# A two-layer gated cross-attention and mixture-of-experts kernel: norms, loads, query products and the bias reordered, with products on a zero tile in four places

## The edit

The maxima leave banks 4 and 5 (spare columns of banks 0 and 1). The second layer's keys are made right after the first's. The first batch's queries come in two halves in both layers, the second between the scores' quarters. A norm has ScalarE's logarithm and exponential as its first guess and one round, where it had three rounds from an integer guess; in layer 1 ScalarE writes most rows that GpSimd wrote. Loads are reordered and some moved from ScalarE's queue to the sync queue; `selin` is copied before GpSimd's norms. The bias is split in three bfloat16 parts. The third batch's results are added within layer 1's attention, the last batch's on ScalarE and GpSimd. Products on a zero tile stand at the start, ahead of layer 1's first turn and ahead of both expert stages.

```diff
-FILLS = 2 * NC3 + 1
+FILLS = 2 * NC3
...
+        turned = spare(0, 2, SPARE, P)
...
             sp.dma_start(scratch[:, 1232:1232 + B * KV], ctxT).then_inc(sem("ctx_in"), 16)
+            sp.dma_start(aw[:, 1, 1, :], attnw[:, 1, 1, :]).then_inc(sem("wk_in"), 16)
...
-            sp.dma_start(aw[:, 1], attnw[:, 1]).then_inc(sem("aw_in1"), 16)
+            sp.dma_start(rw[:, :, :], router).then_inc(sem("rw_in"), 16)
+            sp.dma_start(aw[:, 1, 2:4, :], attnw[:, 1, 2:4, :]).then_inc(sem("aw_in1"), 16)
+            sp.dma_start(aw[:, 1, 0, :], attnw[:, 1, 0, :]).then_inc(sem("aw_in1"), 16)
             for b in range(1, B):
                 load_x(b)
-            sp.dma_start(rw[:, :, :], router).then_inc(sem("rw_in"), 16)
+            sp.dma_start(selin, selects).then_inc(sem("sel_in"), 16)
             sp.dma_start(wox[:, :, 0:D], wo).then_inc(sem("wo_in"), 16)
-            sp.dma_start(selin, selects).then_inc(sem("sel_in"), 16)
...
-                sp.wait_ge(sem(f"qlo_ready{l}"), q_done(l, b))
+                sp.wait_ge(sem(f"qhi_ready{l}"), q_done(l, b))
...
-                for g in range(G):
-                    for part, src in enumerate((qhi, qhi, qlo)):
+                for part, src in enumerate((qhi, qhi, qlo)):
+                    if part == 2:
+                        sp.wait_ge(sem(f"qlo_ready{l}"), q_done(l, b))
+                    for g in range(G):
...
             spread_v(0)
+            spread_q(0, 1)
...
             spread_v(1)
-            spread_q(0, 1)
...
-                    if l == 0 and s == RING:
-                        sp.wait_ge(sem("kbias_in"), 16 * 2 * H)
-                        sp.dma_start(widei, maskT).then_inc(sem("maskT_in"), 16)
...
+                    sp.wait_ge(sem("kbias_in"), 16 * 2 * H)
+                    sp.dma_start(widei, maskT).then_inc(sem("maskT_in"), 16)
 
                     sp.wait_ge(sem("kaug_ready"), 1)
...
+            pool.wait_ge(sem("sel_in"), 16)
+            pool.tensor_copy(sel[:, :, :].rearrange("p g c -> p (g c)"), selin).then_inc(sem("sel_ready"), 1)
...
-            finish_norm(TPB, NT - TPB, "xn_pool")
-            apart("xn_pool", B - 1)
-
-            pool.wait_ge(sem("sel_in"), 16)
-            pool.tensor_copy(sel[:, :, :].rearrange("p g c -> p (g c)"), selin).then_inc(sem("sel_ready"), 1)
+            for b in range(1, B):
+                finish_norm(TPB * b, TPB, "xn_pool")
+                apart("xn_pool", b)
...
+                if l == 0:
+                    pool.wait_ge(sem("y_weighted0"), B)
+                    own = slice(TPB * (B - 1), NT)
+                    link(pool.tensor_tensor(X[:, own, :], X[:, own, :], Yin[:, 0, own, :], ALU.add))
+                    pool.tensor_tensor(X[:, own, :], X[:, own, :], Yin[:, 1, own, :], ALU.add).then_inc(sem("x_pool"), 1)
...
+            def first_seed(i, t0, n):
+
+                act.wait_ge(sem("fvar"), i + 1)
+                y, var = rstd[:, 0, t0:t0 + n], rstd[:, 1, t0:t0 + n]
+                act.activation(y, var, ACT.Ln, scale=-2.0).then_inc(sem("flog"), 1)
+                act.wait_ge(sem("flog"), i + 1)
+                act.activation(y, y, ACT.Exp, scale=-0.5).then_inc(sem("fseed"), 1)
+
+            def first_rows(i, t0, n, signal):
+
+                act.wait_ge(sem("fscale"), i + 1)
+                for t in range(t0, t0 + n):
+                    last = act.activation(XR[:, t, 0, 0:D], X[:, t, :], ACT.Identity, bias=rstd[:, 2, t:t + 1],
+                                          scale=rstd[:, 0, t:t + 1])
+                last.then_inc(sem(signal), 1)
...
+            def keep_awake(count, to):
+
+                blank = zeros[:, 0:D].bitcast(BF16)
+                for _ in range(count):
+                    pe.matmul(to[:, 0:2 * D], blank[:, 0:P], blank, start=True, stop=True)
...
+            def q_first(l, half, groups):
+                pe.wait_ge(sem(f"xt_ready{l}"), 1)
+                for g in groups:
+                    last = pe.matmul(q_half(slice(0, 96), l, half)[1][:, g, :], three(l, 0, g),
+                                     xnT[:, 0, W2Q * half:W2Q * half + W2Q], start=True, stop=True)
+                    if g == G - 1:
+                        last.then_inc(sem(f"q_ps{l}"), 1)
...
-                        last = pe.matmul(to, one[0:1, :], box[0:1, :], start=False, stop=True)
+                        last = pe.matmul(outs[:, i, :], one3[:, :], box3[:, :], start=False, stop=True)
...
             def attention(l):
                 if l == 0:
+                    pe.wait_ge(sem("zero_ready"), 1)
+                    keep_awake(20, bank(7))
+                    pe.wait_ge(sem("cst_in"), 16)
+                    pe.wait_ge(sem("ctx_in"), 16)
                     pe.wait_ge(sem("w3_ready"), 1)
                     k_product(0)
+                    pe.wait_ge(sem("w3_ready"), 2)
+                    k_product(1)
...
+                if l:
+                    pe.wait_ge(sem("x_done0"), 1)
+                    keep_awake(16, bank(3))
                 xn_turn(l, 0)
...
+                q_first(l, 1, (0, 1))
                 pe.wait_ge(sem(f"qlo_ready{l}"), 1)
-                for quarter in range(4):
-                    scores(l, 0, quarter)
+                scores(l, 0, 0)
+                scores(l, 0, 1)
+                q_first(l, 1, (2,))
+                scores(l, 0, 2)
+                q_first(l, 1, (3,))
+                scores(l, 0, 3)
...
                 pe.wait_ge(sem("soff_ready"), l + 1)
                 pe.wait_ge(sem(f"ew_in{l}"), 16)
+                pe.wait_ge(sem(f"xd_in{l}"), 16 * PAIRS)
+                keep_awake(16, bank(5))
...
-            for b in range(B):
-                combine(0, b)
-                if b == 0:
-                    dve.wait_ge(sem("x_done0"), 1)
-                    norm_x(1, 0, 1, True)
-            dve.wait_ge(sem("x_done0"), B)
-            norm_x(1, 1, 1, False)
+            combine(0, 0)
+            dve.wait_ge(sem("xd_in0"), 16 * PAIRS)
+            dve.wait_ge(sem("x_done0"), 1)
+            first_var(0, TPB)
+            first_scale(1, 0, TPB)
+            first_rows(0, 2)
+            combine(0, 1)
+            dve.wait_ge(sem("x_done0"), 2)
+            first_var(TPB, TPB)
+            first_scale(2, TPB, TPB)
```

More of the change, by code:

```diff
@@ L174, in build @@
         box = sb("box", [1, YW])
-        one = sb("one", [1, P])
+        boxs = sb("boxs", [1, 2, YW])
+        boxp = sb("boxp", [1, 3, YW], BF16)
         LA = sb("LA", [P, NT, E])
@@ L250, in bank, with spare @@
             return PS[:, 512 * n:512 * n + 512]
+        def spare(first, count, at, n):
+            return PS[:, 512 * first:512 * (first + count)].rearrange("p (b c) -> p b c", b=count)[:, :, at:at + n]
+        turned = spare(0, 2, SPARE, P)
+        ranks = bank(7)[:, 0:3 * E].rearrange("p (i e) -> p i e", e=E)
+        bases = bank(7)[:, 0:TPB * E].rearrange("p (i e) -> p i e", e=E)
+        outs = bank(7)[:, 0:2 * YW].rearrange("p (i y) -> p i y", i=2)
+        centred = bank(7)[:, 0:LAYERS * E]
+        routed = bank(7)[:, 0:(LAYERS + 1) * E]
         xd = nc.dram_tensor("xd", (E * REGION + E * P, ROW), F32, kind="Internal").ap()
@@ L277, in normalise, with k_banks, k_heads_of @@
                     link(last)
-        def k_banks(l):
-            return PS[:, 2048 * l:2048 * l + 2048].rearrange("p (g c) -> p g c", g=G)[:, :, 0:B * KV]
+        def k_banks(l, part=0):
+            if l == 0:
+                return PS[:, 0:2048].rearrange("p (g c) -> p g c", g=G)[:, :, 0:B * KV]
+            if part == 0:
+                return PS[:, 2048:3072].rearrange("p (b c) -> p b c", b=2)[:, :, 0:3 * KH].rearrange(
+                    "p b (i c) -> p b i c", c=KH)
+            return bank(6)[:, 0:2 * KH].rearrange("p (i c) -> p i c", c=KH)
+        def k_heads_of(rows, l, part=0):
+            if l == 0:
+                return KR[0][rows].rearrange("p (g c) -> p g c", g=G)
+            if part == 0:
+                return KR[1][rows, 0:6 * KH].rearrange("p (b i c) -> p b i c", b=2, c=KH)
+            return KR[1][rows, 6 * KH:8 * KH].rearrange("p (i c) -> p i c", c=KH)
         def k_heads(engine, l, j):
@@ L291, in q_done @@
         def q_done(l, b):
-            return b + 1 + l
+            return b + 2
         def q_half(rows, l, half):
-            n = Q >> l
-            ps = PS[rows, 2048 * half:2048 * half + 2048].rearrange("p (g c) -> p g c", g=G)[:, :, 0:n]
-            return qaug[rows, 0, :, n * half:n * half + n], ps
+            ps = PS[rows, 2048 * half:2048 * half + G * W2Q].rearrange("p (g c) -> p g c", g=G)
+            return qaug[rows, 0, :, W2Q * half:W2Q * half + W2Q], ps
         def rows_of(j):
@@ L387, in _ @@
             spread_v(0)
+            spread_q(0, 1)
+            sp.wait_ge(sem("boxp_ready"), 1)
+            for r in range(3):
+                sp.dma_start(box3[r:r + 1, :], boxp[0:1, r, :]).then_inc(sem("box3_in"), 16)
+            sp.wait_ge(sem("zero_ready"), 2)
```

(162 more changed lines are left out.)

230 lines of the change are left out of this document (138 added, 92 removed).

## The computation

```python
x = x + tanh(g_xattn[0]) * L0_xattn(layernorm(x), ctx, Wq, Wk, Wv, Wo, bo)      # softmax(q k / sqrt(8)) v, @ Wo.T + bo
x = x + tanh(g_ffn[0])   * L0_ffn(layernorm(x), router, w1, b1, w2, b2)         # sum over top 2 of p * (gelu(x w1 + b1) w2 + b2)
x = x + tanh(g_xattn[1]) * L1_xattn(layernorm(x), ctx, ctx, Wq, Wk, Wv, Wo, posq, posk, mask)
x = x + tanh(g_ffn[1])   * L1_ffn(layernorm(x), gate_w, w1, b1, w2, b2)
```

## Where the time went without the edit

| | |
|---|---|
| median of 3 runs | 510.62 us (509.57 to 511.87) |
| profiled execution: its time / its span | 515.51 / 513.7 us |

### Its profile

How to read it: one execution, slowest core, us unless ns; L and a number is a source line. 1 busy time by engine, 2 the same in 40 slices (tenths; PEclk the granted TensorE clock), 3 DMA queues, 4 the chain that set the end, 5 groups by cost and what they waited for, 6 DMA issues and landing times.

```text
span 513.7 us, 10438 instructions
## 1 busy us (share of the span) xinstructions
PE 377.1 (73%) x3114; PEld 306.9 (60%) x3114; DVE 315.6 (61%) x1112; ACT 184.7 (36%) x347; POOL 186.8 (36%) x223
## 2 busy tenths in 40 slices
PE   3565689899860979999907869898992199989850
PEld 2234556576640869888804656665761198989750
DVE  4671456657746447888638366676677266656535
ACT  3323446644422226432323224443453133223213
POOL 9165002223244135555411233322226234444440
PEclk9576889999985789999956789999996599999985
DMA  9930203030504476777465020413001457676708
GB/s 176 208 24 1 63 1 79 21 80 30 191 28 142 130 229 188 218 213 230 138 197 179 1 61 1 104 31 95 21 24 41 144 159 237 187 228 197 235 17 241
DMA packets 60088, 61.54 MB, mean 120 GB/s; under 512 B 19500, under 2 KB 44226, under 8 KB 59618
## 3 DMA queue, kind: packets, MB, share of 16 engines
q1 hardware_dynamic: 50832, 50.00, 35.3%
q0 software_dynamic: 4544, 8.44, 4.7%
q10 hardware_dynamic: 4658, 2.44, 3.0%
HBM read 44.97 MB, written 11.71 MB: 110 GB/s over the span
## 4 chain that ended last, share of the span: by engine, by line
PE 41%; SPq 18%; DMA 12%; DVE 9%; ACT 9%; issue 9%; POOL 1%; POOLq 0%; DVEq 0%; ACTq 0%
SPq L402 7%; PE PS L929 6%; PE PS L1091 5%; PE PS L910 4%; PE PS L1101 4%; PE PS L912 4%; SPq L410 4%; PE PS L872 4%; DMA arenaA<-in_w1b 3%; SPq L417 3%; SPq L371 3%; PE PS L996 2%; PE PS L839 2%; ACT XR L673 2%; DMA aw<-in_attnw 2%
## 5 line engine op out<-in xcount | busy, mean ns | idle before, releaser
L572 POOL DMA_INDIRECT yd<-arenaB,sidx x78 | 80.2, 1028 | 112.6 <-DVE arenaB L1463 104.5
L537 POOL DMA_INDIRECT xd<-XR,dest x64 | 62.3, 974 | 142.9 <-ACT XR L673 128.0
L1091 PE MATMUL PS<-arenaB,arenaA 128*128 128x128 f32 x624 | 88.4, 287 | 12.9 <-DMA arenaA<-in_w1b 9.5
L767 ACT ACTIVATE arenaB<-arenaB 128x512 f32<-128x512 f32 x78 | 49.0, 630 | 128.4 <-DVE arenaB L1448 123.3
L1091 PEld LDWEIGHTS PS<-arenaB,arenaA 128*128 128x128 f32 x624 | 79.9, 200 | 17.5 <-DVE arenaB L1441 9.7
L1448 DVE TENSOR_TENSOR arenaB<-PS,arenaA 128x512 f32<-128x512 f32 x78 | 53.9, 691 | 50.0 <-PE PS L1091 49.3
L1101 PE MATMUL PS<-W,arenaB 128*128 x624 | 84.1, 279 | 0.3 <-issue 0.2
L1205 DVE TENSOR_REDUCE mx<-PS 128x8 f32<-128x616 f32 x64 | 50.1, 798 | 54.8 <-PE PS L872 29.6
L1101 PEld LDWEIGHTS PS<-W,arenaB 128*128 128x128 f32 x624 | 76.5, 194 | 1.0 <-issue 0.7
L910 PE MATMUL PS<-qaug,kaug 128*103 128x256 f32 x192 | 60.0, 335 | 8.7 <-issue 5.3
L912 PE MATMUL PS<-NM,sel 128*103 128x256 f32 x192 | 52.9, 298 | 0.0
(11 more groups left out here) (167 smaller groups left out, 563.8 us busy)
## 6 DMA issues: line engine op xcount, KB each, us to landing
arenaA<-in_w1b SPq DMA_DIRECT2D x78, 322.0 KB, 3.3
arenaA<-xd SPq DMA_DIRECT2D x78, 64.5 KB, 2.9
qaug<-arenaA SPq DMA_DIRECT2D x72, 64.0 KB
W<-in_w SPq DMA_DIRECT2D x2, 2048.0 KB, 9.1
arenaA<-yd SPq DMA_DIRECT2D x16, 256.0 KB, 4.8
yd<-arenaB,sidx POOLq DMA_INDIRECT x78, 3.7
xd<-zeros ACTq DMA_DIRECT2D x2, 516.0 KB, 10.9
X<-in_x SPq DMA_DIRECT2D x4, 256.0 KB, 13.4
```

Source lines behind the costliest of these rows:

```text
L537: pool.indirect_dma_start(xd, bass.IndirectOffsetOnAxis(ap=dest[:, t, k:k + 1], axis=0), XR[:, t, k, :], None).then_inc(sem(f"xd_in{l}"), 16)
L572: pool.indirect_dma_start(yd[l], bass.IndirectOffsetOnAxis(ap=sidx[:, s:s + 1], axis=0), Yb[:, s % 4, :], None, bounds_check=TOPK * B * Q - 1,
L767: act.activation(ge[:, s % 4, :], hb[:, s % 2, :], ACT.Gelu_apprx_tanh)\
L1091: last = pe.matmul(bank(2 + s % 2)[:, P * n:P * n + P], WS[:, s % WRING, P * n:P * n + P], XT[:, s % 2, :], start=True, stop=True)
```

## Timing with the edit

Faster: a run takes 7.9% less time than it did.

The kernel after takes 471.73 us (468.42 to 473.62), beside 511.25 us (509.57 to 514.01) before: ratio 0.9215, 95% interval 0.9143 to 0.9287. Its profiled execution took 468.42 us with a span of 466.6 us, 47.1 us less than the span of before. Where these 47.1 us went is read from windows that end where the same work ends in both traces: the first product for the exponents of layer 0 (start), its last output product (units), the first turn of an expert's rows (routing), the last expert product (experts), then the same for layer 1, with the joint between the layers ahead of its units.

A forecast was written before the change was run, and what follows sets the result against it. TensorE was taken to bound most of both attention passes, and one long chain each the joints. Terms of 13.5, 5, 6, 5, 4 and 3 us sum to 36.5 us; less 4 returned, this gave 478 us, range 462 to 493.

The forecast's parts named there:

- Layer 1's units: In layer 1's attention, the spread of batch 1, issued piece by piece up to its landing at 306 us, can start earlier: 4 us.
- The bias: Layer 0's attention: two fp32 bias products cost 0.84 us a unit; in bfloat16 most goes, 5 us over eight units.
- The start: Before layer 0's first exponents: 6 us for the weight load, 3 for halved query products, 4.5 for a wait; 13.5 us.
- The wait of 4.86 us: First exponents' products of layer 0 wait, supposedly for the selector copy behind GpSimd's norms; copying it first gives 4.5 us.
- the load of the second layer's weights: At the kernel's start, one load of 10.87 us holds up the first batch's turn; splitting the weights gives 6 us.
- The mask's load: Start of the experts: the transposed mask's load precedes a weight load landing 5.94 us after issue; moving it ahead gives 6 us.
- The joint: Between the layers: 6.57 us of query products are halved and two rounds of the root dropped, 5 us.
- The zero products: In the joints between attention passes: products on zeros lift TensorE's clock, 3 us.
- The return of 4 us: Whole kernel: new waits, copies moved onto ScalarE and products that only wait elsewhere give back 4 us of the gain.

## Looking back

### Why the prediction was right in sum and wrong in its parts

Forecast were 478 us, 462 to 493, and faster; 471.73 us were measured. The main cause of the gain is TensorE's time in the attention units: of the 47.1 us between the two profiled spans the units of both layers gave 28.8 us and the start 14.3. The largest single part that was shown is that layer 1's queries are made earlier: with them late again, and the position loads behind them, its units took 13.5 us more and the kernel 484.5 us.

- **Layer 1's units, the step that failed most.** Predicted were 4 us for an earlier spread of batch 1's queries; the units became 16.9 us shorter. With the queries of layer 1's later batches made at their old places and the position loads behind them, these units took 100.3 us in place of 86.8, and TensorE waited 7.1 us for the loads. With the position loads alone put back they took 86.3 us, so the early queries carry it. The prediction read only the wait of batch 1, and the view of before had two more in the units of layer 1, without a named cause:

```profile
PE PS L872 <- DMA qaug<-arenaA: 3.9, 1, 3.9
PE PS L872 <- issue: 3.7, 2, 2.4
```

  The two waits without a cause end 3.5 and 3.7 us after the issue of position loads that stand behind the 12 query pieces; with the queries late, waits at the same two places are named as waits for position loads. Nor did the prediction price the clock: nearly the same products kept TensorE busy for 90.2 us before and 82.7 after. Before, the clock was at its lower level (0.50, 1.2 GHz) at the start of layer 1's units and behind the waits of 3.94 and 2.40 us, but not behind the one of 1.29 us, which ended at 331.80:

```profile
287.62:293.00 5.38, 5.38 (x24) 4.80 (x25) 0.80 (x1) 2.32 (x4) 0.00 (x0) 0.51 0.00 0
306.19:310.00 3.81, 3.81 (x16) 3.18 (x16) 1.20 (x2) 0.60 (x1) 3.42 (x5) 0.50 0.00 0
331.80:336.00 4.20, 4.20 (x44) 3.09 (x44) 2.80 (x11) 1.20 (x2) 0.00 (x0) 1.00 0.07 20
358.00:361.00 3.00, 3.00 (x20) 2.56 (x20) 1.04 (x2) 0.60 (x1) 0.00 (x0) 0.50 0.02 5
```

  The slow first 5.4 us come from the joint ahead of the units and not from a load; after, the units begin at 1.00. The turn of batch 1's rows now stands in the joint's last waits, and with that turn back in the units they began at 0.50 again; that the turn keeps the clock up was not tried apart.
- **The turn of the maxima ahead of the last values, not counted at all.** Put back behind them, the units of the two layers took 3.4 and 4.2 us more and the kernel took 478.27 us. The prediction had passed over an order of two steps that costs, on average, half a microsecond in each of 14 hand-overs.
- **The bias, right.** 5 us were predicted; with the two fp32 products back in each unit, layer 0's units took 102.5 us in place of 97.1, and TensorE was busy for 6.0 us more. The kernel's median, 471.46 us, doesn't show it. With the turn of the maxima this leaves some 3 of the 11.9 us by which layer 0's units became shorter; what gave them was not tried, and two traces of before's code for these units differ by 1.7 us.
- **The start, right in size (13.5 us predicted, 14.3 measured), partly wrong in cause.** The wait of 4.86 us was the selector copy behind GpSimd's norms, as supposed: moving that copy alone in the kernel before gave 504.82 us against 510.25. But the load of the second layer's weights, priced at 6 us, held the first turn by only some 3: the norm's rows were ready at 17.1 us and the turn began at 20.3, 3.2 us later. Some 4 us of the earlier turn come from the norm, whose rows are ready at 13.1 us. Before, two of its small steps took 3.06 and 1.83 us, each ending within 0.03 us of a zeroing by GpSimd; after, the like step took 0.17 us, with those zeroings moved. The rewritten norm gives little of it: its two dropped rounds are worth 1.2 us (1.77 us of steps before, 0.55 after), but VectorE then waits 2.65 us for ScalarE's first guess. All this is read from the two traces and not tried apart. In the timeline of before:

```profile
8.36 3.51 POOL L513 MEMSET qaug<- 32x4096 f32 x1
8.83 3.06 DVE L1158 TENSOR_SCALAR misc<-misc 128x4 f32<-128x4 f32 x1
11.92 1.81 POOL L515 MEMSET NM<- 96x2048 f32 x1
11.93 1.83 DVE L1159 TENSOR_SCALAR misc<-misc 128x4 int32<-128x4 int32 x1
```

  In the timeline of after, the like step:

```profile
8.51 0.17 DVE L1285 TENSOR_SCALAR misc<-misc 128x4 f32<-128x4 f32 x1
```

  The Trainium skill ("SBUF — State Buffer", section "Who interferes with whom") says that VectorE in a mode that uses two ports, which such an operation can enter, and GpSimd lock each other out of a shared port pair for a whole instruction; the trace agrees, with 3.06 us that end with the 3.51 us zeroing.
- **The mask's load, mis-sized.** 6 us were read from a weight load that landed 5.94 us after its issue; layer 0's experts gained 3.0, and 2.6 without the zero products ahead of them. The price was to be had from the same trace: TensorE's wait for that weight load was 3.83 us, and layer 1's experts, with no mask among their loads, took 86.3 us where layer 0's took 88.9. A landing time is no wait. The mask's place was not tried alone.
- **The joint, wrong.** 5 us were predicted for halved query products and fewer rounds of the root; 1.7 were gained. The first turn came 1.7 us sooner behind the last expert product, and behind the turn nothing was gained: ScalarE now scales the last batch's results, eight small steps, ahead of the copy of the transposed rows. The copy came 0.1 us behind the transposes before and 2.2 us behind them after, and TensorE waits 2.96 us for it, which takes back what the halved products give (6.55 us of them in one piece before, 4.49 after). That is read from the traces and not tried. In the timeline of after:

```profile
241.63 1.12 PE L918 MATMUL PS<-cst,XR 128*128 128x128 f32 x4 [0.17 <-ACT XR L729]
...
244.70 0.39 ACT L863 ACTIVATE arenaA<-arenaA,wk 128x128 f32<-128x128 f32 x1
244.99 0.57 ACT L661 ACTIVATE xnT<-PS 128x512 f32<-128x512 f32 x1
...
245.71 1.36 PE L925 MATMUL PS<-xnT,wq 128*96 128x256 f32 x4 [2.96 <-ACT xnT L661]
```

- **The zero products, wrong.** 3 us were predicted. Without any of them the kernel took 466.74 us (ratio 0.916, interval 0.901 to 0.931), which is no slower than with them (0.9215). They raise the clock of the first 7.5 us of layer 0's experts from 0.67 to 0.90, but these experts took 85.8 us with them and 86.2 without, and layer 1's 86.4 and 83.8. The Trainium skill ("TensorE: Matmul & The Clock Gate", Part 1) puts the penalty of the clock's ramp below 1% of a typical kernel's span; the runs agree in that no loss without the products can be measured, and the start took 29.6 us without them and 29.5 with them.
- **The return of 4 us.** This much was taken back for new waits and for copies moved onto ScalarE. The trace shows two: ScalarE's late copy in the joint, 2.96 us, and in layer 0's units 3.08 us for the third batch's rows, which GpSimd now writes batch by batch and for which it had itself waited 8.39 us for VectorE's first guess:

```profile
43.59 0.66 PE L918 MATMUL PS<-cst,XR 128*128 128x128 f32 x4 [3.08 <-POOL XR L288]
```

The forecast gain was 32.5 us, where the medians moved by 39.5 and the two spans by 47.1. The range held, but in part by luck: what was missed in layer 1's units and in the turn of the maxima more than made up for what was counted too high in the mask, the joint and the zero products. The new place of the maxima and the second layer's earlier keys were not tried alone. The single effects don't add up exactly, as one wait hides another.

### What to carry to other kernels

Where TensorE is busy for nearly all of a stage, read every wait at the steps' borders, those without a named cause too, and look at the clock behind them: here three late loads in layer 1, 7.6 us of waits, were followed twice by a clock of 0.50. Put a small product that another engine must still handle ahead of the unit's last big ones, and make a batch's inputs a unit earlier when their transfer takes a dozen issues. Size a load's harm by the wait at its reader or by a like stage without it, not by its time to land.

### What was not expected of the hardware

A VectorE step on 4 elements a partition took 3.06 us beside a GpSimd zeroing of 3.51 us, and 0.17 us without one. Behind waits of 3.94 and 2.40 us inside a busy stage TensorE's clock was at 0.50, behind one of 1.29 us at 1.00. Products on zeros did raise the granted clock of what followed (0.67 to 0.90, and 0.72 to 0.96 in the other layer's first experts), and yet the kernel was no faster for it: 466.74 us without them, 471.73 with them, the intervals of the two ratios overlapping.
